# Key spills, values' rows and fold copies moved back, the slot plan spread over two engines, two more waits filled

## The chip, the cores and the metric

The kernel runs on one core of one Trainium2 chip. The metric is the device time of one execution in microseconds; the median of several runs counts. Engines are named as in the profile: PE is TensorE (PEld its weight loads), DVE VectorE, ACT ScalarE, POOL GpSimd, SP SyncE, which here only issues transfers. A q behind the name is the engine's queue issuing a transfer.

## What is computed

A gated cross-attention block and a gated transformer layer with a mixture of experts, for 4 batches of 512 tokens of 256 values, in float32:

```python
x = x + jnp.tanh(g_xattn[0]) * _L0_xattn_ref(ctx_1024, ctx_1024, _layernorm(x, axis=-1), mask, Wv, Wk, Wq, Wo, bo)
x = x + jnp.tanh(g_ffn[0]) * _L0_ffn_ref(_layernorm(x, axis=-1), ln1_w, ln2_w, wqkv, wo, gate_w, w13, w2)
```

The first attention has 16 heads of 16, keys and values from the context with a mask; the second is causal, with 4 key heads and rotary positions. Each ends in a projection. Behind the second, a root-mean-square norm, a gate with a softmax over 8 experts, and for each token its best two experts (`silu(h @ w1.T) * (h @ w3.T)`, then `w2`), weighted and added.

## The kernel before

Two phases, each a block in which every engine has its own instruction queue; semaphores written out by hand order them.

**Attention phase.** Eight units: cross-attention of batches 0 to 3, then causal attention of batches 0 to 3. A unit has 16 steps of four score tiles. In a step TensorE makes scores for the row maxima (L1318), VectorE takes the maxima (L1124); six steps later the scores are made a second time with the maxima as extra rows of the stacked operand (L1337), ScalarE takes the exponentials (L840), and TensorE multiplies with the values (L1357). The maxima reach the stacked operand by SP's transfers (L534). Queries and keys are split into bfloat16 parts, spilled to DRAM (`spill`, L368: `ka_d` for keys, `qa_d` for queries) and loaded again as a stack of 96 rows per head (`stack`, L440). For the first heads of batch 0 `stack_first` (L361) copies the parts inside SBUF instead.

Work beside the units (loads, normalisations, projections, stacking) is given to each engine as named pieces with due steps (`schedule`, L297 on; each engine's own table of pieces stands at its end). An engine takes its pieces strictly in order of the steps, and where two have the same step, in the order of the list. The first entry, `run(-1, ...)`, is the start, before there are scores. SP's pieces of the start: step 4 of `prep_a` is `prep_a_keys` (the first keys' copies, the mask row, the spill of batch 0's keys to `ka_d`), step 7 `prep_a_queries` (the first queries' copies), step 8 the next mask and context and half of the query spill (ScalarE issues the other half), step 9 `stack_a` (waits until the key spill has landed, loads the stacked keys of 12 heads: 1152 KB), step 12 the stacked queries. `load_va` loads `ctx_n`, the context with tokens on partitions. GpSimd copies it into the values' tile `va`, 4 heads at a time (`spread_va`, L629): three of these copies stand at steps 8, 9 and 11 of its queue, ahead of batch 1's mask and key work (`prep_a`, L584 to L608, step 12), the fourth behind. ScalarE's two key roundings of batch 1 (L772, steps 12 and 13) stand in its queue ahead of batch 1's query parts (L786), which VectorE's remainder (L944) and TensorE's second projection (L1230) follow, between the fourth and the fifth score step. In the start TensorE also folds weights (`fold_rest`): VectorE copies three small constants and the folded product.

The end of the phase, for the last batch: statistics (L906, L910), a chain on GpSimd of three short links and a power of -0.5 (L679 to L682), the sum on VectorE (L1064), the normalised rows (`end_b_norm`, L1075), gate product (L1278), router (L1096 to L1112).

**Expert phase.** VectorE works out for each of the 2 x 2048 choices its expert's tile and slot; one-hot tables of tile (`tile_hot`, L1662) and slot (`slot_hot`, L1669) for both choices, and `tile_data`, the tile table times the token tile (on VectorE for choice 0, L1666; on GpSimd for choice 1, L1492) and times the place (ScalarE, L1592), are multiplied on TensorE (L1544, one group of 16 matmuls for each choice) into the list of rows. From it come `tile_expert_i`, `row_in` (L1680) and `row_out` (L1683), each told by `plan_done`. Then 39 tiles of 128 rows: GpSimd gathers rows (L1502), TensorE transposes them (L1561), multiplies them with an expert's weights (L1571: 32 matmuls; L1580: 8), and GpSimd adds the result to the output (L1511).

`keep_busy` (L73) issues matmuls whose result nobody reads, in places where TensorE waits.

Of the kernel before, what the change touches and what calls it, by code (L numbers as in the profile page):

```python
# [18 lines left out]
ALU = mybir.AluOpType  # L19
# [3 lines left out]
B, S, D = 4, 512, 256  # L23
# [3 lines left out]
P = 128  # L27
# [45 lines left out]
def keep_busy(nc, bank, ident, count):  # L73

    ones = ident[:].bitcast(BF16)
    for _ in range(count):
        nc.tensor.matmul(bank, ones[:, 0:P], ones.unsqueeze(1).to_broadcast([P, 2, 2 * P]), start=True, stop=True)

# [28 lines left out]
def attention_phase(nc, a, tanh_g, ln2, ident, route, tables, earlier, tile_prefix, w13, w2, w13_in, w2_in,  # L107
# [5 lines left out]
    with ExitStack() as ctx:  # L113
# [75 lines left out]
        def stacks(c):  # L189
# [72 lines left out]
        base_done, gate_ps, gate_d_done, gate_e_done, gate_done = (sem("base_done"), sem("gate_ps"), sem("gate_d_done"),  # L262
                                                                   sem("gate_e_done"), sem("gate_done"))
        gate_read, router_dve, gate_scaled = sem("gate_read"), sem("router_dve"), sem("gate_scaled")
        base_spilled, normed_spilled = sem("base_spilled"), sem("normed_spilled")
# [21 lines left out]
        def schedule(run, pieces):  # L287


            def beside(*named):  # L290
                out = {}
                for step, name, b in named:
                    for at, f in pieces.get(name, {}).items():
# [4 lines left out]
            run(-1, beside((0, "fold_queries", 0), (0, "load_x", 0), (0, "load_context", 0), (0, "prep_a", 0),  # L298
                           (1, "spill_bias", 0), (1, "load_x", 1), (1, "load_va", 0), (4, "first_keys", 0),
                           (7, "fold_rest", 0), (8, "first_queries", 0), (8, "next_rows", 1), (8, "load_context", 1),  # L300
# [86 lines left out]
        def _(sp):  # L387
# [22 lines left out]
            def prep_a_keys(b):  # L410
                wait(sp, key_done, b + 1)
                if b == 0:

                    stack_first(sp, stacks(0)[1], key_parts, K_PARTS, 0, first_keys_in[0])
                    wait(sp, rows_set, 16 * len(constant_rows))
                    stack_bias(0)
                spill(sp, ka_d[b], key_parts, K_PARTS, ka_spilled)

            def prep_a_queries(b):
                if b == 0:  # L420
                    wait(sp, qa2, NC)
                    stack_first(sp, stacks(0)[0], q_parts, Q_PARTS, 0, first_queries_in[0])
                    return
                spill_bias(b)
                for c in range(NC):
                    wait(sp, qa2, b * NC + c + 1)
                    spill(sp, qa_d[b, :, :, c:c + 1, :], q_parts[:, :, c:c + 1, :], Q_PARTS, qa_spilled)
# [124 lines left out]
        def _(pool):  # L552
# [121 lines left out]
            def end_b(b):  # L674

                tb_chain.begin(b)
                link = tb_chain.link
                wait(pool, tb_stats, b + 1)
                link(nc.gpsimd.tensor_tensor(sc[:, 0, :], mv[:, :, 0], mv[:, :, 0], ALU.mult))  # L679
                link(nc.gpsimd.tensor_tensor(sc[:, 2, :], mv[:, :, 1], sc[:, 0, :], ALU.add))  # L680
                link(nc.gpsimd.tensor_scalar(sc[:, 3, :], sc[:, 2, :], EPS, None, ALU.add))
                nc.gpsimd.tensor_tensor(sc[:, 1, :], sc[:, 3, :], half[:], ALU.pow).then_inc(tb_rstd, 1)  # L682
# [54 lines left out]
        def _(act):  # L737
# [77 lines left out]
            def b_values(b):  # L815
# [3 lines left out]
                nc.scalar.activation(vb[b % VB_BUFS][:, :, :, 0:HD], in_heads, ACT.Copy).then_inc(vb_done, 1)  # L819

            def h2T_0(b):
                wait(act, gate_done, b)
                transposed(tb_t_ps, tb_t, h2T, None, 0)(b)
# [5 lines left out]
            def run(c, beside):  # L829
# [28 lines left out]
                for f, piece in left_over(beside, j):  # L858
# [12 lines left out]
                           8: lambda b: (b_values(b), b_part1(2)(b))},  # L871
                "end_b": {4: h2T_0, 5: transposed(tb_t_ps, tb_t, h2T, None, 1)},
                "router": {1: router}})

        @block.vector
        def _(dve):
# [176 lines left out]
            def end_b_stats(i):  # L1053
                def f(b):
                    if i == 0:
                        tb_chain.begin(b)
                    dve.wait_ge(yb_read, b * 2 + i + 1)
                    moments(tb_chain, z, tb_stats, i)
                return f

# [9 lines left out]
            def end_b_norm(i):  # L1070
                def f(b):
                    wait(dve, tb_rstd, b + 1)
                    wait(dve, normed_spilled, b * 16)
# [42 lines left out]
            def run(c, beside):  # L1116
# [46 lines left out]
            schedule(run, {  # L1163
                "fold_queries": {2.75: fold_queries}, "fold_rest": {1: fold_rest}, "gates": {2: gates},
                "next_rows": {0: prep_a_stats(0), 0.25: prep_a_stats(1), 1.5: prep_a_norm(0), 1.75: prep_a_norm(1)},
# [12 lines left out]
        def _(pe):  # L1178
# [91 lines left out]
            def router(b):  # L1270
# [10 lines left out]
                if b == B - 1:  # L1281
                    keep_busy(nc, q_banks[2], ident, 22)

# [97 lines left out]
def expert_phase(nc, a, tanh_g, ln2, ident, route, tables, earlier, tile_prefix, w13, w2, w13_in, w2_in,  # L1381
# [7 lines left out]
    with ExitStack() as ctx:  # L1389
# [95 lines left out]
        def _(pool):  # L1485
# [8 lines left out]
            pool.wait_ge(weights_spilled, B * 16)  # L1494
            pool.wait_ge(plan_done, 3)

# [8 lines left out]
            def scatter(k, i):  # L1505

                pause(pool, pool_passed, added, k * 16)
                nc.gpsimd.tensor_copy(rows_o[i][:], row_out[:, bass.ds(k, 1)]).then_inc(rows_o_done, 1)
# [16 lines left out]
        def _(pe):  # L1525
# [9 lines left out]

            keep_busy(nc, spare_bank, ident, 45)
            for n in range(PICKS):
                if n % ALL_NT == 0:
                    if n:
                        keep_busy(nc, spare_bank, ident, 6)  # L1540
                    pe.wait_ge((first_told, tile_told)[n // ALL_NT], 1)
                    pe.wait_ge(place_told, CHOICES)
                    pe.wait_ge(hot_done, n // ALL_NT + 1)
                ins = nc.tensor.matmul(slot_bank, slot_hot[:, n, :], tile_data[:, n, :, :].rearrange("p i k -> p (i k)"),  # L1544
                                       start=n == 0, stop=n == PICKS - 1)
            ins.then_inc(slots_ps, 1)
            keep_busy(nc, spare_bank, ident, 23)
            pe.wait_ge(plan_done, 3)
            pe.wait_ge(w2_in, E * 16)
# [4 lines left out]
            def stage(s, i, pair):  # L1554

                down_expert = expert(s - 2) if has(s, 2) else None
                if has(s, 0):
                    wait(pe, gathered[i], (pair + 1) * 16)
                    wait(pe, h_t_done, s)
# [27 lines left out]
        def _(act):  # L1587

            for c in reversed(range(CHOICES)):
                n = slice(c * ALL_NT, (c + 1) * ALL_NT)  # L1590
                act.wait_ge(tile_hot_done, CHOICES - c)
                nc.scalar.activation(tile_data[:, n, 1, :], tile_hot[:, n, :], ACT.Copy,  # L1592
                                     scale=place).then_inc(place_told, 1)
            act.wait_ge(plan_done, 1)
            act.wait_ge(w13_in, E * NC * 16)
# [17 lines left out]
        def _(dve):  # L1613
# [47 lines left out]
            for n in reversed(of_choice):  # L1661
                nc.vector.tensor_tensor(tile_hot[:, n, :], pick_bf[:, 0, n].unsqueeze(2).to_broadcast(wide_tiles),  # L1662
                                        tile_no_bf[:].unsqueeze(1).to_broadcast(wide_tiles),
                                        ALU.is_equal).then_inc(tile_hot_done, 1)
            dve.wait_ge(tile_hot_done, 2)
            nc.vector.tensor_tensor(tile_data[:, of_choice[0], 0, :], tile_hot[:, of_choice[0], :],  # L1666
                                    told_tile[:].unsqueeze(2).to_broadcast(wide_tiles), ALU.mult).then_inc(first_told, 1)
            for n in of_choice:
                nc.vector.tensor_tensor(slot_hot[:, n, :], pick_bf[:, 1, n].unsqueeze(2).to_broadcast(wide_slots),  # L1669
# [136 lines left out]
```

## Time and profile before

| | us |
|---|---|
| median of 3 runs | 815.53 (812.67 to 816.23) |
| the profiled execution | 818.77 |
| its span, from the first instruction to the last | 817.0 |
| PE busy in it | 724.0 (89%) |
| DVE busy | 504.8 (62%) |
| ACT busy | 418.1 (51%) |
| POOL busy | 273.0 (33%) |

A busy share is an average over stages with different limits. The page's slices, its chain of work that ended last, and the trace's rows in order of time say which engine or transfer a stage waits for. A row in order of time gives the start in us from the span's start, the duration in us, engine, line, operation, tiles and shape, how many instructions are merged, and in brackets how long the engine was idle before it and what ended that. The tile name `w` stands for several views of the two expert weight tiles, which hold parts, keys and values during attention.

### The profile page before, as it was taken

What the parts mean: (1) busy time and instruction counts of PE and PEld (TensorE: products, weight loads), DVE (VectorE), ACT (ScalarE), POOL (GpSimd) and SP (SyncE); (2) the same over time, 40 slices, a digit from 0 to 9 for tenths busy, and PEclk for the clock granted to TensorE, in tenths of its full rate; (3) what the DMA queues carried; (4) which work ended last, traced back from release to release, by engine and by line L of the source; (5) the groups of instructions that cost most, each with busy time, mean ns of one, the idle gap of its engine ahead of it and who ended that gap; (6) DMA issues with size and microseconds to landing.
All of it is one profiled execution on the core that took longest, in us unless ns stands there. A gap on an engine that the chain in (4) does not pass through costs nothing. (4 is left out here: it accounts for less than half of the span.)

```text
span 817.0 us, 14154 instructions
## 1 busy us (share of the span) xinstructions
PE 724.0 (89%) x4828; PEld 425.7 (52%) x4829; DVE 504.8 (62%) x956; ACT 418.1 (51%) x836; POOL 273.0 (33%) x367
## 2 busy tenths in 40 slices
PE   6659888889989989989998897998899999999992
PEld 2212222323323323544554553544699999999992
DVE  4458677599889888678677785737433333333330
ACT  2127667466667666656556565531344444444430
POOL 4353245023322412412311101112255555555542
PEclk9758999899999999999999999999999999999996
DMA  7898817412811620633765534241123333232231
GB/s 152 253 294 219 273 42 231 131 53 59 232 67 23 181 69 2 177 97 102 234 170 177 129 106 130 79 156 53 27 40 47 51 50 45 48 52 46 46 40 19
DMA packets 48942, 89.92 MB, mean 110 GB/s; under 512 B 9575, under 2 KB 34155, under 8 KB 47727
## 3 DMA queue, kind: packets, MB, share of 16 engines
q1 hardware_dynamic: 36266, 64.42, 27.1%
q0 software_dynamic: 11136, 23.17, 13.4%
q10 hardware_dynamic: 1492, 1.70, 1.0%
q8 instruction: 28, 0.46, 0.2%
q14 instruction: 20, 0.16, 0.1%
HBM read 54.07 MB, written 34.15 MB: 108 GB/s over the span
## 5 line engine op out<-in xcount | busy, mean ns | idle before, releaser
L840 ACT ACTIVATE probs<-score_k 128x512 f32<-128x512 f32 (+3 forms) x512 | 245.8, 512 | 177.9 <-PE score_k L1337 89.4
L1124 DVE TENSOR_REDUCE neg_max<-score_q 128x2 f32<-128x1024 f32 (+3 forms) x256 | 256.7, 1016 | 97.7 <-PE score_q L1318 50.3
L1337 PE MATMUL score_k<-w 99*128 99x512 bf16 (+3 forms) x384 | 140.9, 367 | 28.3 <-DMA w<-max_rows 21.1
L1318 PE MATMUL score_q<-w 97*128 97x512 bf16 (+3 forms) x384 | 143.3, 381 | 8.1 <-DVE neg_max L1124 7.4
L1571 PE MATMUL up<-h_t,up_weights 128*128 128x128 f32 x1248 | 147.4, 277 | 0.0
L1571 PEld LDWEIGHTS up<-h_t,up_weights 128*128 128x128 f32 x1248 | 144.1, 194 | 0.1
L1318 PEld LDWEIGHTS score_q<-w 97*128 97x128 bf16 x384 | 38.3, 101 | 117.1 <-DVE neg_max L1124 63.1
L1699 DVE TENSOR_TENSOR g_t<-up,silu 128x512 f32<-128x512 f32 x39 | 27.0, 692 | 102.5 <-ACT silu L1608 102.5
L1602 ACT ACTIVATE up_weights<-w 128x2048 f32 x39 | 74.4, 1911 | 17.2 <-issue 7.8
L1608 ACT ACTIVATE silu<-up 128x512 f32<-128x512 f32 x39 | 23.3, 597 | 111.7 <-PE up L1571 111.7
L1337 PEld LDWEIGHTS score_k<-w 99*128 99x128 bf16 x384 | 38.0, 99 | 80.4 <-ACT probs L840 29.1
L1511 POOL DMA_INDIRECT out<-y,rows_o x39 | 62.2, 1594 | 50.4 <-DVE y L1705 49.5
L1580 PE MATMUL y_bank<-w,g_t 128*128 x312 | 73.7, 380 | 0.0
L1357 PE MATMUL pv<-probs,w 128*32 128x512 f32 x512 | 72.8, 642 | 0.0
L721 POOL TENSOR_TENSOR packed<-turned,rec 128x256 f32<-128x256 f32 x32 | 21.1, 661 | 126.2 <-DVE rec L1150 126.1
L1580 PEld LDWEIGHTS y_bank<-w,g_t 128*128 128x128 f32 x312 | 56.3, 190 | 6.2 <-issue 0.2
L1321 PE MATMUL score_q<-mask_qk,ident_bf 128*128 128x128 bf16 x256 | 56.8, 222 | 0.0
L1341 PE MATMUL score_k<-mask_kq,ident_bf 128*128 128x128 bf16 x256 | 56.5, 222 | 0.0
L1502 POOL DMA_INDIRECT h<-normed_d,rows_i x39 | 39.5, 1012 | 31.3 <-POOL rows_i L1500 31.3
L1357 PE MATMUL pv<-probs,vb 128*32 128x128 f32 (+3 forms) x512 | 48.9, 454 | 0.4 <-ACT probs L840 0.4
L1337 PE MATMUL score_k<-qb_stack,kb_stack 99*128 99x512 bf16 (+3 forms) x128 | 39.1, 311 | 10.0 <-DMA qb_stack<-max_rows 8.7
L1318 PE MATMUL score_q<-kb_stack,qb_stack 97*128 97x128 bf16 (+3 forms) x128 | 39.6, 310 | 2.4 <-DVE neg_max L1124 2.4
(204 smaller groups left out, 857.0 us busy)
## 6 DMA issues: line engine op xcount, KB each, us to landing
w<-in_w POOLq DMA_DIRECT2D x24, 512.0 KB, 4.8
w<-ka_d SPq DMA_DIRECT2D x3, 1536.0 KB, 11.8
w<-qa_d SPq DMA_DIRECT2D x3, 1536.0 KB, 9.6
x<-in_x SPq DMA_DIRECT2D x8, 512.0 KB, 7.4
ka_d<-w SPq DMA_DIRECT2D x4, 768.0 KB, 7.4
qb_d<-w SPq DMA_DIRECT2D x8, 384.0 KB, 3.1
w<-qb_d SPq DMA_DIRECT2D x2, 1536.0 KB
qb_stack<-qb_d SPq DMA_DIRECT2D x2, 1536.0 KB, 9.9
```

The costliest lines, as they stand in the source:

```text
L840: nc.scalar.activation(probs[:, e % PT_QUADS, i, q0:S], score_k[n % SK_BUFS][:, q0:S], ACT.Exp, scale=SCALE[is_b(cc)]).then_inc(exp_done, 1)
L1124: nc.vector.tensor_reduce(neg_max[:, h // GH, (h - 1) % GH * NT + t:h % GH * NT + t + 1:NT], score_q[pair % SQ_PAIRS][:, :, 0:width], AX.X ...
L1318: ins = nc.tensor.matmul(bank[:, 0:width], stacks(c)[0][0:ROWS_MAX, h, t * P:(t + 1) * P], stacks(c)[1][0:ROWS_MAX, kv(c, h), 0:width], st ...
L1321: ins = nc.tensor.matmul(bank[:, width - P:width], ident_bf[:], mask_qk[:], start=False, stop=True)
L1337: ins = nc.tensor.matmul(score_k[n % SK_BUFS][:, q0:S], stacks(cc)[1][0:ROWS_EXP, kv(cc, h), kt * P:(kt + 1) * P], stacks(cc)[0][0:ROWS_EX ...
L1341: ins = nc.tensor.matmul(score_k[n % SK_BUFS][:, q0:q0 + P], ident_bf[:], mask_kq[:], start=False, stop=True)
L1357: ins = nc.tensor.matmul(pv[STRIP * h:STRIP * (h + 1), q0:S], (vb[(cc - B) % VB_BUFS] if is_b(cc) else va)[:, kt, kv(cc, g * GH + h), :], ...
L1502: nc.gpsimd.indirect_dma_start(h[i][:], None, normed_d[:], bass.IndirectOffsetOnAxis(rows_i[i][:], 0)).then_inc(gathered[i], 16)
L1511: nc.gpsimd.indirect_dma_start(a["out"], bass.IndirectOffsetOnAxis(rows_o[i][:], 0), y[i][:], None, compute_op=ALU.add).then_inc(added, 16)
L1571: ins = nc.tensor.matmul(bank[:, f, :], up_weights[:, 1 - i, c, w * FF + f * P:w * FF + (f + 1) * P], h_t[:, 1 - i, c, :], start=c == 0, s ...
L1580: ins = nc.tensor.matmul(y_bank[i][:], g_t[:, i, f, :], w2[:, down_expert, f, :], start=f == 0, stop=f == NF - 1)
L1602: nc.scalar.activation(up_weights[:, i, :, :], w13[:, bass.ds(e, 1), :, :].squeeze(1), ACT.Copy).then_inc(up_weights_done, 1)
```

## The change

- SP: the spill of batch 0's keys goes behind the first queries' copies; the load of `ctx_n` for batch 0 goes from step 1 to step 10 of the start, behind the load of the stacked keys.
- VectorE, start: the fold copies go half a step back, behind the statistics of batch 1.
- Last batch, end of attention: square and sum of the statistics are made on VectorE instead of GpSimd, and the normalised rows on ScalarE instead of VectorE.
- Plan: the product of tile table and token tile for choice 0 goes from one VectorE instruction to 16 ScalarE instructions; choice 1 goes first on VectorE (slot table) and TensorE; GpSimd's gathers and TensorE wait for two plan results, not three, and the first scatter for the third.
- `keep_busy`: 18 instead of 22 behind the gate product, 40 instead of 45 and 24 instead of 23 in the plan; 12 new ones of half the width before the second tile's transposes.

```diff
-                           (1, "spill_bias", 0), (1, "load_x", 1), (1, "load_va", 0), (4, "first_keys", 0),
+                           (1, "spill_bias", 0), (1, "load_x", 1), (10, "load_va", 0), (4, "first_keys", 0),
...
             def prep_a_keys(b):
...
-                spill(sp, ka_d[b], key_parts, K_PARTS, ka_spilled)
+                if b:
+                    spill(sp, ka_d[b], key_parts, K_PARTS, ka_spilled)
             def prep_a_queries(b):
                 if b == 0:
                     wait(sp, qa2, NC)
                     stack_first(sp, stacks(0)[0], q_parts, Q_PARTS, 0, first_queries_in[0])
+                    spill(sp, ka_d[0], key_parts, K_PARTS, ka_spilled)
                     return
...
-                link(nc.gpsimd.tensor_tensor(sc[:, 0, :], mv[:, :, 0], mv[:, :, 0], ALU.mult))
-                link(nc.gpsimd.tensor_tensor(sc[:, 2, :], mv[:, :, 1], sc[:, 0, :], ALU.add))
-                link(nc.gpsimd.tensor_scalar(sc[:, 3, :], sc[:, 2, :], EPS, None, ALU.add))
+                if b < B - 1:
+                    link(nc.gpsimd.tensor_tensor(sc[:, 0, :], mv[:, :, 0], mv[:, :, 0], ALU.mult))
+                    link(nc.gpsimd.tensor_tensor(sc[:, 2, :], mv[:, :, 1], sc[:, 0, :], ALU.add))
+                    link(nc.gpsimd.tensor_scalar(sc[:, 3, :], sc[:, 2, :], EPS, None, ALU.add))
+                else:
+                    wait(pool, tb_var, 1)
...
+            def last_norm(b):
+                if b == B - 1:
+                    wait(act, tb_rstd, b + 1)
+                    wait(act, normed_spilled, b * 16)
+                    for t in range(NT):
+                        ins = nc.scalar.activation(norm[:, t, :], z[:, t, :], ACT.Copy, scale=sc[:, 1, t:t + 1])
+                    ins.then_inc(tb_norm, 1)
...
+                    if b == B - 1 and i == 1:
+                        dve.wait_ge(tb_stats, B)
+                        nc.vector.tensor_tensor(sc[:, 0, :], mv[:, :, 0], mv[:, :, 0], ALU.mult).then_inc(tb_square, 1)
+                        dve.wait_ge(tb_square, 1)
+                        nc.vector.scalar_tensor_tensor(sc[:, 3, :], sc[:, 0, :], EPS, mv[:, :, 1], ALU.add,
+                                                       ALU.add).then_inc(tb_var, 1)
...
-                "fold_queries": {2.75: fold_queries}, "fold_rest": {1: fold_rest}, "gates": {2: gates},
+                "fold_queries": {2.75: fold_queries}, "fold_rest": {1.5: fold_rest}, "gates": {2: gates},
...
-            pool.wait_ge(plan_done, 3)
+            pool.wait_ge(plan_done, 2)
...
             def scatter(k, i):
+                if isinstance(k, int) and k == 0:
+                    pool.wait_ge(plan_done, 3)
...
-            for n in range(PICKS):
+            for k in range(PICKS):
+                n = (k + ALL_NT) % PICKS
...
-            pe.wait_ge(plan_done, 3)
+            pe.wait_ge(plan_done, 2)
...
                 if has(s, 0):
+                    if isinstance(s, int) and s == 1:
+                        keep_busy(nc, y_bank[1][:].rearrange("p (i n) -> p i n", i=1), ident, 12)
                     wait(pe, gathered[i], (pair + 1) * 16)
...
+            for n in range(ALL_NT):
+                ins = nc.scalar.activation(tile_data[:, n, 0, :], tile_hot[:, n, :], ACT.Copy, scale=float(n))
+            ins.then_inc(first_told, 1)
...
-            dve.wait_ge(tile_hot_done, 2)
-            nc.vector.tensor_tensor(tile_data[:, of_choice[0], 0, :], tile_hot[:, of_choice[0], :],
-                                    told_tile[:].unsqueeze(2).to_broadcast(wide_tiles), ALU.mult).then_inc(first_told, 1)
-            for n in of_choice:
+            for n in reversed(of_choice):
```

## Rows read from the trace of the kernel before

**Rows 1.** In order of time, ScalarE and TensorE, 44 to 62 us.

```profile
44.99 0.60 ACT L786 ACTIVATE w<-side 128x512 bf16<-128x512 f32 x1 [0.52 <-DMA qa_d<-w]
46.96 2.07 PE L1230 MATMUL side<-w,fold_qk 128*128 128x512 f32 x2 [1.06 <-DVE w L944]
49.49 1.89 PE L1318 MATMUL score_q<-w 97*128 97x512 bf16 x4 [0.46 <-DMA w<-qa_d]
61.20 0.61 PE L1337 MATMUL score_k<-w 99*128 99x512 bf16 x1 [5.71 <-DMA w<-max_rows]
```

**Rows 2.** In order of time, SP's issues of transfers, first keys and first maxima.

```profile
17.34 3.84 SPq L361 DMA_DIRECT2D w<-w  x6
...
53.59 1.18 SPq L534 DMA_DIRECT2D w<-max_rows  x2
```

**Rows 3.** Stretches: length, busy time of each engine, granted clock, DMA share, GB/s.

```profile
34.00:45.00 11.00, 10.12 (x23) 2.95 (x22) 7.07 (x6) 2.72 (x4) 7.01 (x5) 0.50 0.92 299
...
50.00:61.00 11.00, 4.06 (x9) 0.56 (x7) 5.49 (x7) 1.78 (x6) 3.76 (x3) 0.50 1.03 358
```

**Rows 4.** In order of time, GpSimd, 30 to 47 us.

```profile
30.33 1.20 POOL L629 COPY w<-ctx_n 128x256 f32<-128x256 f32 x3
35.49 1.94 POOL L584 TENSOR_SCALAR w<-w 128x512 f32<-128x512 int32 x1 [3.96 <-DMA w<-in_mask]
...
44.54 2.12 POOL L603 TENSOR_TENSOR w<-key_res,w 128x1024 bf16<-128x1024 f32 x1 [1.17 <-ACT w L772]
```

**Rows 5.** The page's transfers: issuer, how many, KB each, median us to landing.

```profile
ka_d<-w SPq DMA_DIRECT2D x4, 768.0 KB, 7.4
qb_d<-w SPq DMA_DIRECT2D x8, 384.0 KB, 3.1
```

**Rows 6.** The transfers issued from 33.3 to 34 us, the same columns.

```profile
w<-ka_d SPq DMA_DIRECT2D x1, 1152.0 KB, 10.0
```

**Rows 7.** In order of time, the end of attention, 554 to 558 us.

```profile
554.13 1.95 PE L1278 MATMUL side<-w_gate,ctx_n 128*128 128x8 f32 x16 [0.15 <-ACT ctx_n L760]
...
555.15 1.04 POOL L682 TENSOR_TENSOR sc<-sc,half 128x4 f32<-128x4 f32 x1
555.94 4.91 PE L77 MATMUL score_q<-ident 128*128 128x512 bf16 x22
...
557.28 0.18 DVE L1096 TENSOR_TENSOR lg<-side,sc 128x32 f32<-128x32 f32 x1
```

**Rows 8.** Groups by line and shape, ScalarE: busy us, mean ns of one.

```profile
L854 ACT ACTIVATE max_rows<-max_blocks 32x32 bf16<-32x32 bf16 x128 | 28.6, 224 | 4.4 <-DVE max_blocks L1137 3.2
```

**Rows 9.** In order of time, the plan, 569 to 579 us.

```profile
569.30 0.80 DVE L1662 TENSOR_TENSOR tile_hot<-pick_bf,tile_no_bf 128x624 bf16<-128x624 bf16 x1
569.41 1.54 ACT L1592 ACTIVATE tile_data<-tile_hot,slot_tables 128x624 bf16<-128x624 bf16 x2 [10.34 <-DVE tile_hot L1662]
569.53 1.66 POOL L1492 TENSOR_TENSOR tile_data<-tile_hot,told_tile 128x624 bf16<-128x624 bf16 x1 [7.22 <-DVE tile_hot L1662]
...
570.13 1.72 DVE L1666 TENSOR_TENSOR tile_data<-tile_hot,told_tile 128x624 bf16<-128x624 bf16 x1
...
576.40 0.75 PE L1544 MATMUL up<-tile_data,slot_hot 128*128 128x78 bf16 x16 [0.16 <-DVE slot_hot L1669]
...
577.79 0.18 DVE L1680 TENSOR_SCALAR row_in<-slots 128x39 int32<-128x39 f32 x1
...
578.39 0.18 DVE L1683 TENSOR_SCALAR row_out<-slots 128x39 int32<-128x39 f32 x1
```

**Rows 10.** Stretches at the first expert tile, the columns of rows 3.

```profile
582.30:585.70 3.40, 1.38 (x11) 1.18 (x12) 1.06 (x6) 0.99 (x1) 1.22 (x3) 1.00 0.14 40
585.70:589.10 3.40, 3.40 (x19) 3.40 (x18) 0.28 (x2) 0.00 (x0) 1.71 (x3) 0.50 0.24 56
```

**Rows 11.** The chain that ended last, the first two tiles' products.

```profile
585.17 5.20 PE up L1571 x32
590.59 3.57 PE up L1571 x32
```

More of the change, by code:

```diff
@@ L75, in keep_busy @@
     ones = ident[:].bitcast(BF16)
+    copies = bank.shape[-1] // (2 * P) if len(bank.shape) == 2 else 1
     for _ in range(count):
-        nc.tensor.matmul(bank, ones[:, 0:P], ones.unsqueeze(1).to_broadcast([P, 2, 2 * P]), start=True, stop=True)
+        nc.tensor.matmul(bank, ones[:, 0:P], ones.unsqueeze(1).to_broadcast([P, copies, 2 * P]), start=True, stop=True)
 def build(nc, a):
@@ L263, in attention_phase @@
                                                                    sem("gate_e_done"), sem("gate_done"))
+        tb_square, tb_var = sem("tb_square"), sem("tb_var")
         gate_read, router_dve, gate_scaled = sem("gate_read"), sem("router_dve"), sem("gate_scaled")
@@ L871, in _ @@
                            8: lambda b: (b_values(b), b_part1(2)(b))},
-                "end_b": {4: h2T_0, 5: transposed(tb_t_ps, tb_t, h2T, None, 1)},
+                "end_b": {4: h2T_0, 5: transposed(tb_t_ps, tb_t, h2T, None, 1), 5.5: last_norm},
                 "router": {1: router}})
@@ L1071, in f @@
                 def f(b):
+                    if b == B - 1:
+                        return
                     wait(dve, tb_rstd, b + 1)
@@ L1281, in router @@
                 if b == B - 1:
-                    keep_busy(nc, q_banks[2], ident, 22)
+                    keep_busy(nc, q_banks[2], ident, 18)
             def kv(c, h):
@@ L1534, in _ @@
             nc.tensor.matmul(count_bank, totals[:], tile_prefix[:, P:], start=True, stop=True).then_inc(rank_ps, 1)
-            keep_busy(nc, spare_bank, ident, 45)
-            for n in range(PICKS):
+            keep_busy(nc, spare_bank, ident, 40)
+            for k in range(PICKS):
+                n = (k + ALL_NT) % PICKS
                 if n % ALL_NT == 0:
-                    if n:
+                    if k:
                         keep_busy(nc, spare_bank, ident, 6)
                     pe.wait_ge((first_told, tile_told)[n // ALL_NT], 1)
-                    pe.wait_ge(place_told, CHOICES)
-                    pe.wait_ge(hot_done, n // ALL_NT + 1)
+                    pe.wait_ge(place_told, k // ALL_NT + 1)
+                    pe.wait_ge(hot_done, k // ALL_NT + 1)
                 ins = nc.tensor.matmul(slot_bank, slot_hot[:, n, :], tile_data[:, n, :, :].rearrange("p i k -> p (i k)"),
-                                       start=n == 0, stop=n == PICKS - 1)
+                                       start=k == 0, stop=k == PICKS - 1)
             ins.then_inc(slots_ps, 1)
-            keep_busy(nc, spare_bank, ident, 23)
-            pe.wait_ge(plan_done, 3)
+            keep_busy(nc, spare_bank, ident, 24)
+            pe.wait_ge(plan_done, 2)
             pe.wait_ge(w2_in, E * 16)
```

## Prediction

> **What bounds the kernel now.** I read the chain that ended last first: from 585 us to the end it is TensorE alone, one expert tile after another, and no line of that loop is edited. So the change can only act on how early that loop starts, and at which clock. Ahead of it, I read the page's slices for stretches where no engine is near full: the first 61 us, and the stretch from about 553 to 585 us (the last statistics, the router, the plan, the first gathers). In the time-ordered rows of these two I looked for who waited last.
>
> In the first stretch three things end almost together. ScalarE's first query part of batch 1 starts at 44.99, held by the query spill for only 0.52 us [rows 1]; TensorE's scores of the fifth step start at 49.49, 0.46 us behind a load [rows 1]; and the first pass-two score matmul starts at 61.20, after 5.71 us of waiting for the maxima rows, which SP had issued at 53.59 [rows 1, 2]. Those rows stood behind other transfers: the queues moved 358 GB/s from 50 to 61, against 299 from 34 to 45 [rows 3]. From there on the units run one after another, so a delay at 61.20 is a delay of the end.
>
> **The start, part by part.** The statistics of batch 1 go ahead of the fold copies on VectorE, and SP's copies of the first queries go ahead of three key spills; both bring the first four score steps forward. I cost this at nothing, because the fifth step does not follow the fourth alone: TensorE's queue holds two projections of batch 1 between them, and their input goes through GpSimd. If that cover were gone, these two edits would be worth up to the waits named above.
>
> The edit that counts is the load of the values' rows (ctx_n), now issued on SP after the load of the stacked keys. What waits for it: GpSimd's three copies of ctx_n stand in its queue ahead of batch 1's key work. They ran from 30.33 to 31.53, and then GpSimd was idle until the mask arrived and began at 35.49 [rows 4]. So ctx_n may land as late as 34.3 for free; each us beyond delays batch 1's mask, its key remainders, and ScalarE, whose in-order queue holds both key rounds ahead of the query part at 44.99.
>
> When does it land? Two ways, call the time T.
> By bytes: SP's six copies of the first keys took 3.84 us to issue, 0.64 each [rows 2]. The six of the queries then run from about 21.9 to 25.7, and the spill follows. From there to the end of ctx_n the rings carry 1536 KB of key spill, 768 of mask and context, 1536 of query spill, 1152 of stacked keys and 512 of ctx_n: 5504 KB, 5.64 MB. At 358 and 299 GB/s [rows 3] that is 15.7 to 18.9 us. A lightly loaded 384 KB store landed in 3.1 us [rows 5], of which 1.1 is its bytes at 358 GB/s, so 2.0 is fixed. T is 25.7 + 2.0 + 15.7 to 18.9 = 43.4 to 46.6, if all flows without a pause.
> By landings: the last of the spills is issued at about 27.5, and such a spill took 7.4 [rows 5]; SP must see it landed, so the stacked keys go out near 34.9. They took 10.0 to land [rows 6], part of it behind transfers that would now be further along: with a third of that off, 41.6, in full 44.9; ctx_n's 0.52 MB adds 1.5: T = 43.1 to 46.4. The spill, freed of its crowd, may save 2 us of this, so I keep 41.5 as the low end. I take T = 44.5.
>
> GpSimd's key work then starts at T + 1.3 = 45.8, not 35.49: 10.3 us late. ScalarE was free for the query part 8.98 us after GpSimd's start (44.99 less the wait of 0.52) [rows 1, 4], so now at 54.8. Then 0.60 for it, some 0.75 on VectorE, and the second projection (2.07, [rows 1]): the fifth score step starts at about 58.2, not 49.49. From that step to the issue of the maxima took 53.59 - 49.49 = 4.1, so 62.3.
> Queued ahead of them: batch 1's key spill (issued when GpSimd ends, 46.66 + 10.3 = 57.0 [rows 4]) and the next mask and context, 2304 KB or 2.36 MB, 6.6 us at 358 GB/s. They end near 57.0 + 2.0 + 6.6 = 65.6; the maxima land some 0.4 later, at 66.0. Without a queue it would be 62.3 + 2.0 = 64.3. So pass two starts 3.1 to 4.8 us late; I take **+4.8**, as the spill is issued so shortly before. For other T it moves one for one: nothing lost at T = 39.7, 1.8 at 41.5, 6.9 at 46.6. It is only half of the 10.3 because the backlog that made TensorE wait 5.71 has drained by then.
>
> **The end of attention.** The last normalisation leaves VectorE for ScalarE, and three of GpSimd's links become two short ones on VectorE. VectorE's router began at 557.28, behind that normalisation [rows 7]. What else it needs is the gate product, which ends at 554.13 + 1.95 = 556.08, and the root, which ended at 555.15 + 1.04 = 556.19 [rows 7] and comes no later with fewer links. So the router starts between 556.15 and 556.25: **-1.1**, or -1.0 if the root comes no earlier. ScalarE's four scaled copies (0.4 us each, an estimate between its 0.22 of 32 columns [rows 8] and the 0.60 of 512 [rows 1]) end under the router's first half, and ScalarE's next work is the router's exponential. If they ended behind it, each us would count.
>
> **The plan.** VectorE loses the product of L1666: 1.72 us [rows 9]. But the same engine built a table of the same size in 0.80, and L1666 ended 0.66 after GpSimd's own product (569.53 + 1.66 = 571.19): 0.92 of it looks like being held. The first slot table now stands in that place, so I give it the same hold: the saving is 1.72 - 0.92 = **-0.8** (1.72 if the slow instruction was slow by itself, 0.66 if the hold lasts to 571.19).
> The Trainium skill, "SBUF — State Buffer", section "Who interferes with whom", says the same against the change: a VectorE instruction with two SBUF inputs and a GpSimd instruction that reads SBUF exclude one another for the length of whichever began first. By it the saving is 0.66; without it 1.72.
> ScalarE takes that product over as 16 small instructions: at 0.224 each [rows 8] 3.6 us, behind its two table copies, which end at 570.95 [rows 9]: 574.6. The second slot table, which released TensorE's second group at 576.40 [rows 9], is now there at about 575.4, later than 574.6, so ScalarE's work is hidden by 0.8; at 0.30 each it would cost 0.4.
> GpSimd and TensorE go on after the second of the plan's three results: L1680 instead of L1683, 578.39 - 577.79 = **-0.6** [rows 9]. The scatter, which now waits for the third, comes after a whole tile's work.
> The fillers are cut by 4 and 5 and lengthened by 1, to fit; they price at nothing while TensorE waits for others.
>
> **The first expert tile.** Twelve fillers of half width go between the first two transposes. From 582.3 to 585.7 TensorE was busy 1.38 of 3.40 us, and then stood at half clock (0.50, 1.2 GHz) from 585.7 to 589.1 [rows 10]; the first 32 products took 5.20 against 3.57 for the next [rows 11]. With the wait filled and the other filler ending where the first gather lands, I expect the clock to stay: **-1.6**. The gather of the third tile moves with the plan, so it doesn't take its place. If the clock falls anyway it is 0. The fillers themselves: 22 wide ones took 4.91 us [rows 7], 0.22 each, so twelve of half the width some 1.3, which fits the 3.40 - 1.38 = 2.0 us of idle time there; at the wide ones' price, 2.7, they would cost 0.7.
>
> **Sum.** Start +4.8; end -1.1 - 0.8 - 0.6 - 1.6 = -4.1; together +0.7. On the profiled execution (818.77, its span 817.0) that is 819.5; on the median of 815.53, 3.2 below it, **816.2**. About 0.5%, 4.1 us, is what a measurement here can tell from no change, so the forecast is no change.
>
> **The rivals.**
> A: ctx_n is on time. If rings don't hold it behind the stacked keys, T is below 36, GpSimd is not delayed, and the start gains what its waits leave: the 0.5 at 44.99 and up to 2.5 of the 5.71 from an earlier, emptier queue. With -4.1 that is -5 to -7: 809.5. For it: the queues went from 299 to 358 GB/s when they were fed without a pause [rows 3]; against it: the load is issued last, and 5.64 MB go with it. Chance 0.13.
> B: slower. ctx_n lands later still, because ring time is lost while SP waits for the spill to land and the stacked keys go slowly. It decides from T = 39.7 + 4.1 + 4.1 = 47.9; at T = 49 the start costs 9.3, in all +5.2: 820.7. For it: the 5.64 MB were summed without a pause; also a clock that stays low adds 1.6 to it. Chance 0.23.
> C: the clock falls all the same and the fillers cost their upper price, with the rest as forecast: +0.7 + 1.6 + 0.7 = +3.0, 818.5, still no change. Chance 0.1.
> Forecast: 0.54.
>
> **How the numbers follow.** Faster is A, 0.13, with 0.02 from early ends of T in the forecast: 0.15. Slower is B and a little of C: 0.25. Same: 0.60. The range takes T from 41.5 (+1.8 - 4.1, 813.2) to 46.6 (+6.9 - 4.1, 818.3), and reaches toward A and B: 811 to 821.
>
> **What would show it.** GpSimd's first copy of ctx_n at 44 to 45 and its mask step behind it; ScalarE's query part near 55; pass two near 66. The router's first instruction directly behind the gate product; the first slot table lasting about 3.1 us, the second 2.2; the third plan result after the first gather's start; 32 products in 3.6 us at a clock of 1.0. The forecast is wrong if GpSimd's copies start before 40 (faster) or after 48 (slower).

## The result and the profile after

| | before | after |
|---|---|---|
| median of 20 runs, us | 817.91 (812.67 to 821.17) | 822.51 (817.83 to 832.49) |
| ratio, 95% interval | | 1.0065 (1.0045 to 1.0085) |
| the profiled execution, its span | 818.77, 817.0 | 820.27, 818.5 |
| PE, DVE busy, us | 724.0, 504.8 | 714.2, 503.0 |
| ACT, POOL busy, us | 418.1, 273.0 | 421.7, 272.1 |

The change makes the kernel slower, by 0.0065 x 817.91 = 5.3 us (3.7 to 7.0); the ratio is taken from the runs in the fast state, which leaves out the 832.49. The forecast was no change, 816.2, or +0.7 us; the median lies 1.5 above the top of the range. Part of that is the base: three runs gave 815.53, twenty give 817.91, and 1.0065 x 815.53 = 820.8 would lie inside. But 5.3 us are more than the 4.1 that the forecast called no change, and what came is rival B.

The kernel after in order of time (columns as in the rows of before): first the start, then the end of attention and the plan.

```profile
34.68 1.06 SPq L444 DMA_DIRECT2D w<-ka_d  x1
35.78 1.03 SPq L487 DMA_DIRECT2D ctx_n<-in_ctx_n  x1
...
49.80 1.09 POOL L633 COPY w<-ctx_n 128x256 f32<-128x256 f32 x3 [22.32 <-DMA ctx_n<-in_ctx_n]
50.85 1.94 POOL L588 TENSOR_SCALAR w<-w 128x512 f32<-128x512 int32 x1
...
59.72 0.58 ACT L793 ACTIVATE w<-side 128x512 bf16<-128x512 f32 x1
...
61.08 2.07 PE L1253 MATMUL side<-w,fold_qk 128*128 128x512 f32 x2 [19.89 <-DVE w L959]
...
62.95 1.91 PE L1341 MATMUL score_q<-w 97*128 97x512 bf16 x4
...
67.35 1.19 SPq L538 DMA_DIRECT2D w<-max_rows  x2
...
71.46 0.61 PE L1360 MATMUL score_k<-w 99*128 99x512 bf16 x1 [2.21 <-DMA w<-max_rows]
...
559.60 1.42 POOL L689 TENSOR_TENSOR sc<-sc,half 128x4 f32<-128x4 f32 x1 [7.50 <-DVE sc L1078]
559.80 1.95 PE L1301 MATMUL side<-w_gate,ctx_n 128*128 128x8 f32 x16
...
561.79 0.19 DVE L1119 TENSOR_TENSOR lg<-side,sc 128x32 f32<-128x32 f32 x1 [1.01 <-PE side L1301]
...
573.92 1.66 POOL L1515 TENSOR_TENSOR tile_data<-tile_hot,told_tile 128x624 bf16<-128x624 bf16 x1 [7.09 <-DVE tile_hot L1693]
...
575.25 2.09 ACT L1623 ACTIVATE tile_data<-tile_hot 128x39 bf16<-128x39 bf16 x16
...
580.07 0.75 PE L1570 MATMUL up<-tile_data,slot_hot 128*128 128x78 bf16 x16 [0.16 <-DVE slot_hot L1697]
...
582.06 0.18 DVE L1711 TENSOR_SCALAR row_out<-slots 128x39 int32<-128x39 f32 x1
```

The same kernel's transfers issued from 24 to 36 us (issuer, how many, KB each, us to landing):

```profile
w<-ka_d SPq DMA_DIRECT2D x1, 1152.0 KB, 12.6
...
ctx_n<-in_ctx_n SPq DMA_DIRECT2D x1, 512.0 KB, 14.0
```

Its stretches, the columns of [rows 3]:

```profile
34.00:41.00 7.00, 5.90 (x12) 1.66 (x12) 5.67 (x6) 0.00 (x0) 0.00 (x0) 0.57 1.09 381
...
41.00:50.00 9.00, 0.19 (x1) 0.00 (x0) 0.60 (x1) 0.00 (x0) 0.20 (x1) 0.50 1.01 216
```

The slot tables by tile (ns min/median/max, first and last start), and the first two tiles' products in the chain that ended last:

```profile
L1697 DVE TENSOR_TENSOR slot_hot<-pick_bf,slot_no_bf x2: 2279/2798/3318, 574.4 to 577.6; 128x2048 bf16<-128x2048 bf16 x2
```

```profile
588.20 3.57 PE up L1599 x32
591.99 3.57 PE up L1599 x32
```

What to see. The stacked keys are issued at 34.68, where I had put them (34.9). But ctx_n, issued next, takes 14.0 us and lands at 49.8. GpSimd's three copies, which ran at 30.33 before [rows 4], have waited 22.32 us for it; the mask step follows directly, then ScalarE, the second projection (TensorE waited 19.89 us for it), the fifth score step (62.95 for 49.49 [rows 1]), the maxima (67.35 for 53.59 [rows 2]) and pass two, the second making of the scores, at 71.46 for 61.20 [rows 1]: **10.26 late**. From 41 to 50 us no engine does anything worth naming.

The root's power ends at 561.02, before the gate product, and the router follows that directly. ScalarE's sixteen copies end at 577.34, before the second slot group at 580.07, and the third plan result (582.06) has nobody waiting. The end gives back what was forecast, step by step, in this pair of executions ([rows 7, 9, 11] for before):

| from, to | before | after | difference | forecast |
|---|---|---|---|---|
| gate product's start, router | 3.15 | 1.99 | -1.16 | -1.1 |
| router, second slot group | 19.12 | 18.28 | -0.84 | -0.8 |
| second slot group, first tile's products | 8.77 | 8.13 | -0.64 | -0.6 |
| first, second tile's products | 5.42 | 3.79 | -1.63 | -1.6 |

The profiled executions differ by only 1.5 us. From pass two to the gate product this one of after took 488.34 us and that of before 492.93, with nothing edited between. Over this pair and the kernels below, the seven executions that start pass two near 60 or 61 took 490.2 to 496.5 there (mean 492.9), the five that start it at 68 or later 488.1 to 494.8 (mean 490.6). Some 2 us of a late start may be regained on the way; with such spreads that isn't settled, so the parts are priced by times.

### The profile page after: what moved, and what is told of

Same layout as the page of the kernel before. It is cut to its first block and busy times, and to the rows that moved or that the text cites. A ratio compares the mean times of both kernels' runs of the same rounds, so it can differ in the third digit from the quotient of the medians.

```text
span 818.5 us, 14176 instructions
## 1 busy us (share of the span) xinstructions
PE 714.2 (87%) x4832; PEld 422.8 (52%) x4833; DVE 503.0 (61%) x953; ACT 421.7 (52%) x856; POOL 272.1 (33%) x364
## 5 line engine op out<-in xcount | busy, mean ns | idle before, releaser
L1341 PE MATMUL score_q<-w 97*128 97x512 bf16 (+3 forms) x384 | 140.4, 373 | 9.7 <-DVE neg_max L1147 9.4
L1599 PE MATMUL up<-h_t,up_weights 128*128 128x128 f32 x1248 | 145.7, 275 | 0.0
L1380 PE MATMUL pv<-probs,w 128*32 128x512 f32 x512 | 69.9, 619 | 0.0
```

What stands on the lines that cost most here:

```text
L1341: ins = nc.tensor.matmul(bank[:, 0:width], stacks(c)[0][0:ROWS_MAX, h, t * P:(t + 1) * P], stacks(c)[1][0:ROWS_MAX, kv(c, h), 0:width], st ...
L1380: ins = nc.tensor.matmul(pv[STRIP * h:STRIP * (h + 1), q0:S], (vb[(cc - B) % VB_BUFS] if is_b(cc) else va)[:, kt, kv(cc, g * GH + h), :], ...
L1599: ins = nc.tensor.matmul(bank[:, f, :], up_weights[:, 1 - i, c, w * FF + f * P:w * FF + (f + 1) * P], h_t[:, 1 - i, c, :], start=c == 0, s ...
```

## The experiments

Theory: the load of ctx_n is what costs, through GpSimd's in-order queue; the end saves about what was forecast. Rivals: the moved key spill costs (the stacked keys come later), or the end has turned into a loss.

**e1, load early again** (the kernel after, one entry put back; 12 runs).

```diff
-                           (1, "spill_bias", 0), (1, "load_x", 1), (10, "load_va", 0), (4, "first_keys", 0),
+                           (1, "spill_bias", 0), (1, "load_x", 1), (1, "load_va", 0), (4, "first_keys", 0),
```

> The changed kernel with one part undone: the load of ctx_n stands at step 1 of SP's queue again. Theory (the late load holds GpSimd's three copies, and with them batch 1's key work): the copies start near 30 us, ScalarE's query part of batch 1 near 45, pass two at 61 or a little before; the end keeps its gain of about 4.2, so some 813.5 with before at 817.9. Rival (the key spill, which now stands behind the first queries, delays the stacked keys and so all that follows): pass two stays at 66 or later, time 820 or more.

813.61 against 816.02 of before, ratio 0.9966 (0.9931 to 1.0002). In order of time:

```profile
27.57 1.20 POOL L633 COPY w<-ctx_n 128x256 f32<-128x256 f32 x3
...
36.15 1.94 POOL L588 TENSOR_SCALAR w<-w 128x512 f32<-128x512 int32 x1 [7.38 <-DMA w<-in_mask]
...
59.88 0.61 PE L1360 MATMUL score_k<-w 99*128 99x512 bf16 x1 [5.33 <-DMA w<-max_rows]
```

The copies end long before the mask is there, as before, and pass two starts at 59.88. One entry of a list carries the loss: by the two ratios to before, 1.0065 / 0.9966 = 1.0099, or 8.1 us.

**e2, copies late** (the kernel after, GpSimd's copies behind batch 1's key work; 12 runs).

```diff
-                           (11, "first_spill", 0), (8, "spread_va", 0), (9, "stack_a", 0), (12, "next_keys", 1)))
+                           (11, "first_spill", 0), (13, "spread_va", 0), (9, "stack_a", 0), (12, "next_keys", 1)))
```

> The changed kernel with the load of ctx_n as late as in it, but GpSimd's four copies of ctx_n five steps later, behind batch 1's key work. Theory (GpSimd's order turns a late load into a delay): the load lands near 49 as before, yet the query part starts near 45 and pass two at 61 or before; time near 813.5, as with the early load. Rival (the transfers themselves are late: 0.5 MB more stand ahead of what TensorE needs): pass two at 66 to 71, time 820 to 823.

815.48, ratio 0.9991 (0.9964 to 1.0018). In order of time:

```profile
35.42 1.94 POOL L588 TENSOR_SCALAR w<-w 128x512 f32<-128x512 int32 x1 [7.92 <-DMA w<-in_mask]
...
47.04 0.60 ACT L793 ACTIVATE w<-side 128x512 bf16<-128x512 f32 x1 [2.65 <-DMA qa_d<-w]
48.66 1.43 POOL L633 COPY w<-ctx_n 128x256 f32<-128x256 f32 x4
...
63.17 0.61 PE L1360 MATMUL score_k<-w 99*128 99x512 bf16 x1 [4.97 <-DMA w<-max_rows]
```

ctx_n is still loaded behind the stacked keys and lands at 34.12 + 12.5 = 46.6, but no key work is queued behind its copies: pass two is 2.0 late, where it is 7.4 to 10.3 late in the executions that keep GpSimd's order (table below). So 5 to 8 us are the order of GpSimd's queue; by the two ratios, 1.0065 / 0.9991 = 1.0074, 6.0 us. The other 2 are transport, as the rival said in part: ScalarE's query part now waits 2.65 us for the query spill, against 0.52 [rows 1].

**e3, the end alone, and e4, the start alone** (the kernel before, with one or the other half of the diff; 12 runs of e3, only six of e4).

Of e3, and of e4 (its key spill and fold copies as in e11, below):

```diff
-            pool.wait_ge(plan_done, 3)
+            pool.wait_ge(plan_done, 2)
...
-            pe.wait_ge(plan_done, 3)
+            pe.wait_ge(plan_done, 2)
```

```diff
-                           (1, "spill_bias", 0), (1, "load_x", 1), (1, "load_va", 0), (4, "first_keys", 0),
+                           (1, "spill_bias", 0), (1, "load_x", 1), (10, "load_va", 0), (4, "first_keys", 0),
```

> The kernel before with the end of the change alone (statistics and normalisation moved, plan spread, fillers); the start is that of before. Theory: the end is worth what its terms said, 4.1 to 4.3 us: 813.7 with before at 817.9, and a clock of 1.0 at the first expert tile. Rival (the end gains only its 1.1 + 0.8 + 0.6, the clock falls all the same): 815.4.

> The kernel before with the start of the change alone (key spill, load of ctx_n, fold copies). Theory: the start costs the measured difference plus what the end gives back, 4.6 + 4.2 = 8.8: 826.7 with before at 817.9; pass two near 71. Rival (the 10 us at pass two are given back by later waits, and the rest of the change gained less): 822 to 823.

e3 815.28, ratio 0.9967 (0.9931 to 1.0003); e4 825.13, ratio 1.012 (1.0072 to 1.0167), both against 816.02. The start costs 9.8 us (5.9 to 13.6); the end saves 2.7 in e3 (between 5.6 saved and 0.2 lost), and 1.0065 / 1.012, 4.4 us, between e4 and the full change. e4 in order of time, and its chain:

```profile
49.69 1.09 POOL L631 COPY w<-ctx_n 128x256 f32<-128x256 f32 x3 [22.56 <-DMA ctx_n<-in_ctx_n]
...
71.34 0.61 PE L1339 MATMUL score_k<-w 99*128 99x512 bf16 x1 [2.20 <-DMA w<-max_rows]
```

```profile
590.52 5.20 PE up L1573 x32
```

The start goes as in the full change, so the end has not turned into a loss, and the first tile's products run at half clock, as in before [rows 11]. The 2.7 of e3 lies nearer to its rival's 2.5 than to the 4.2 of the theory, though its first tile ran at full clock in the trace (3.74 us); the interval holds both, and nothing too.

**e8, the load just ahead of the stacked keys** (the kernel after; one execution).

```diff
-                           (1, "spill_bias", 0), (1, "load_x", 1), (10, "load_va", 0), (4, "first_keys", 0),
+                           (1, "spill_bias", 0), (1, "load_x", 1), (9, "load_va", 0), (4, "first_keys", 0),
```

> The changed kernel with the load of ctx_n one step earlier, directly ahead of the load of the stacked keys (1152 KB) on SP. Theory (ctx_n landed at 49.7 because the stacked keys and the queue around them move at about 216 GB/s, not at the 299 to 358 of the sum): without the stacked keys ahead of it, it lands at 40 to 43, and GpSimd's copies follow at once; pass two at 62 to 64. Rival (ctx_n lands late because SP issues it late, behind the wait for the key spill): it would land at 46 or later, and pass two near 68.

812.52. In order of time, and the transfer:

```profile
33.10 0.79 SPq L487 DMA_DIRECT2D ctx_n<-in_ctx_n  x1
...
41.59 1.09 POOL L633 COPY w<-ctx_n 128x256 f32<-128x256 f32 x3 [14.12 <-DMA ctx_n<-in_ctx_n]
...
63.30 0.61 PE L1360 MATMUL score_k<-w 99*128 99x512 bf16 x1 [2.25 <-DMA w<-max_rows]
```

```profile
ctx_n<-in_ctx_n SPq DMA_DIRECT2D x1, 512.0 KB, 8.4
```

One place earlier in SP's order takes the load from 14.0 to 8.4 us and pass two from 10.3 late to 2.1. The time of issue doesn't explain it: in e12, below, ctx_n was issued at 34.22, 1.1 us later than here, and GpSimd's copies started 5.3 us later (46.91). It is the stacked keys ahead of it that make it late.

**e5, e12, e10 and e9, the fillers before the second tile.** e5 and e12 are the same kernel, the one after without the twelve; e10 is e1 without them; e9 is the kernel before with only them. One execution each.

```diff
-                    if isinstance(s, int) and s == 1:
-                        keep_busy(nc, y_bank[1][:].rearrange("p (i n) -> p i n", i=1), ident, 12)
```

> The changed kernel without the twelve fillers ahead of the second tile's transposes. Theory (the wait between the transposes lets the clock fall): a stretch at half clock begins near the first 32 products, which take 5.4 us instead of 3.74, as before the change. Rival (the plan's other filler, which now ends where the first gather lands, is enough): 3.74 and no such stretch.

> The kernel before with nothing but the twelve fillers of half width ahead of the second tile's transposes. Theory (the wait between the two transposes lets the clock fall, and filling it is enough): no stretch at half clock at the first 32 products, which take 3.74 us and not 5.37. Rival (the first gap, between the plan's filler and the first gather, is enough to make it fall): 5.37 and a stretch at half clock, as before.

> The changed kernel with the early load of ctx_n and without the twelve fillers: a second look at the clock without them, at another moment. If the plan's filler alone keeps the clock, the first 32 products take 3.74 us again; if the look without fillers fell well by its moment only, some of these looks show 5.4 and a stretch at half clock there.

> The changed kernel without the twelve fillers, looked at once more. As for the look with the early load: 3.74 us if the plan's filler is enough, 5.4 in some looks if not.

e5 825.12, e12 821.74, e10 812.07, e9 816.42; single times of kernels whose runs spread by 8 us and more tell nothing here, so their first tile is read. In the chain of e12, in that of e10, and in order of time in e9:

```profile
589.81 3.57 PE up L1597 x32
```

```profile
580.10 3.57 PE up L1597 x32
```

```profile
583.80 3.74 PE L1574 MATMUL up<-h_t,up_weights 128*128 128x128 f32 x32
```

All are at full clock, and e5 too. (In order of time the products of e4's first tile, at half clock, last 5.37.) So the fillers were not needed in the three executions of the new plan without them, and the gain of 1.6 can't be given to them. From the gate product to the second tile's products the old plan took 588.28 - 552.86 = 35.42 us with the fillers (e9) and 34.83 without (e11, below, also at full clock): there they cost 0.6. The new plan took 32.19 with them (after) and 32.27 without (e12), so its gain is not the fillers' doing.

**e6, no product on GpSimd** (the kernel after, its other table product on ScalarE too, 32 small instructions; one execution).

```diff
-            nc.gpsimd.tensor_tensor(tile_data[:, n, 0, :], tile_hot[:, n, :],
-                                    told_tile[:].unsqueeze(2).to_broadcast(wide_tiles), ALU.mult).then_inc(tile_told, 1)
...
+            for c, told in ((1, tile_told), (0, first_told)):
+                for n in range(ALL_NT):
+                    at = c * ALL_NT + n
+                    ins = nc.scalar.activation(tile_data[:, at, 0, :], tile_hot[:, at, :], ACT.Copy, scale=float(n))
+                ins.then_inc(told, 1)
```

> The changed kernel with GpSimd's product of tile table and token tile given to ScalarE too, as 16 more small instructions. Theory (the first slot table is held by GpSimd's product): the first slot table takes 2.28 us instead of 3.32, as the second. ScalarE's 32 instructions of 0.13 us then end last, so TensorE's second group comes only some 0.5 us earlier against the tile tables. Rival (the first slot table is slow for another reason, its place behind the tile tables): 3.3 us as before.

819.26. The slot tables by tile:

```profile
L1693 DVE TENSOR_TENSOR slot_hot<-pick_bf,slot_no_bf x2: 2284/2286/2287, 574.2 to 576.4; 128x2048 bf16<-128x2048 bf16 x2
```

Both tables take 2.28: the first one's 3.32 in the kernel after was 1.04 of being held by GpSimd's product.

**e11, key spill and fold copies alone** (the kernel before with two of the three start edits; 12 runs).

```diff
-                spill(sp, ka_d[b], key_parts, K_PARTS, ka_spilled)
+                if b:
+                    spill(sp, ka_d[b], key_parts, K_PARTS, ka_spilled)
...
+                    spill(sp, ka_d[0], key_parts, K_PARTS, ka_spilled)
...
-                "fold_queries": {2.75: fold_queries}, "fold_rest": {1: fold_rest}, "gates": {2: gates},
+                "fold_queries": {2.75: fold_queries}, "fold_rest": {1.5: fold_rest}, "gates": {2: gates},
```

> The kernel before with two of the start's three edits: key spill behind the first queries, fold copies behind the statistics; ctx_n and the whole end as before. Theory (these two only bring the first scores forward, and the fifth step hangs on batch 1's key work): first scores 4 to 5 us earlier, pass two at 60 to 61, time within 2 us of before. Rival (they carry the gain that the late load hides): pass two at 57 or before, 4 us faster.

816.25 against 818.42, ratio 0.9975 (0.9953 to 0.9997). In order of time, stretches at the first tile, and its chain:

```profile
60.92 0.61 PE L1339 MATMUL score_k<-w 99*128 99x512 bf16 x1 [5.19 <-DMA w<-max_rows]
```

```profile
584.40:587.80 3.40, 1.31 (x10) 1.11 (x11) 0.99 (x5) 1.07 (x1) 1.33 (x3) 1.00 0.14 40
```

```profile
587.33 3.57 PE up L1573 x32
```

The key spill costs nothing, and that rival falls. The ratio even gives a gain of 2.0 us (0.2 to 3.8); pass two moves by 0.28 only, so where it comes from isn't shown. TensorE was as idle at the first tile as in before (1.31 of 3.40 us, against 1.38 [rows 10]), and yet the clock stayed.

**e7, a version of my own** (e1, with e6's plan and batch 1's mask and context loaded earlier; 12 runs).

```diff
-                           (7, "fold_rest", 0), (8, "first_queries", 0), (8, "next_rows", 1), (8, "load_context", 1),
+                           (7, "fold_rest", 0), (8, "first_queries", 0), (8, "next_rows", 1), (5, "load_context", 1),
```

> A version meant to beat both: ctx_n at step 1 again, GpSimd's product on ScalarE, and SP's load of batch 1's mask and context at step 5, ahead of the first queries' copies, since GpSimd waits for that mask in the kernel with the early load (7.4 us, to 36.2). Theory: batch 1's key work starts near 30 us, ScalarE's query part is held by the query spill alone (42 instead of 45), pass two near 58; with the end's 4.2 and 0.5, time 810 to 812 with before at 816 to 818. Rival (the 768 KB ahead of the first queries delay the first scores and the stacks by as much): 813 to 815, as with the early load.

810.88 against 816.44, ratio **0.9945 (0.9916 to 0.9975)**, faster than both kernels. Pass two in order of time:

```profile
59.30 0.61 PE L1360 MATMUL score_k<-w 99*128 99x512 bf16 x1 [4.66 <-DMA w<-max_rows]
```

It starts only 0.6 earlier than in e1: the first query part now waits 4.12 us for the query spill. Its interval overlaps e1's, so what the early context adds isn't told apart from the rest.

## Where the prediction was right and where it was wrong

**The path was right.** ctx_n, GpSimd's copies, batch 1's key work, ScalarE, the fifth score step, the maxima, pass two: each was late in this order. The rule that the start loses T - 39.7, with T read at GpSimd's first copy, held within 0.5 us in every kernel with that chain:

| kernel | T | T - 39.7 | pass two after 61.20 |
|---|---|---|---|
| after | 49.80 | 10.1 | 10.26 |
| e4 | 49.69 | 10.0 | 10.14 |
| e6 | 48.47 | 8.8 | 9.23 |
| e5 | 47.60 | 7.9 | 8.25 |
| e12 | 46.91 | 7.2 | 7.41 |
| e8 | 41.59 | 1.9 | 2.10 |

**The step that failed is T**, "By landings" and "By bytes" alike: 44.5 taken, 46.6 as the upper end, 49.8 measured, and 46.9 at the earliest of the five executions with this start. The mis-sized term is the landing of the stacked keys. I took a third off their 10.0 us [rows 6] for an emptier queue, so 6.7 to 10.0. They took 8.4 to 10.0 where ctx_n was not issued next to them and the stacked queries came after they had landed (before, e3, e7, e9, e10, e11), and 11.6 to 13.4 with ctx_n issued just behind or just ahead of them (after, e2, e4, e5, e6, e12; e8). My 1.5 for ctx_n behind them came out at 1.3 to 2.5. In the profiled execution 34.68 + 12.6 + 2.5 = 49.8 stands in place of 34.9 + 6.7 to 10.0 + 1.5. The sum by bytes failed in its rate and in its bytes: from 25.7 to 49.8 the queues moved 276 GB/s on average, not 299 to 358, and so 6.65 MB, not 5.64. It had left out the stacked queries (1152 KB, issued at 41.10), and the slow part came late: 216 GB/s from 41 to 50.

**Rival B** named both its cause (the stacked keys go slowly) and its point (47.9); by the rule T = 49.8 gives a start of 10.1 and in all +6.0, against 5.3 measured. The profiled execution is the latest of the five with this start; their mean T of 48.5 gives a start of 8.8, and with an end of -4.1 to -2.5 in all +4.7 to +6.3. Two of the five lie below 47.9. B's chance, 0.23, was too low, since nothing in [rows 3, 6] showed those queues at a high rate with only such loads left.

**The two first edits of the start** I had put at nothing. They cost nothing, but e11's ratio gives a gain of 2.0 us (0.2 to 3.8) that the sum did not have and no row explains.

**The end** was right in its three steps of -1.1, -0.8 and -0.6, and ScalarE's work stayed hidden. For the hold I took 0.92, and e6 shows 1.04; the slot tables started 1.76 sooner behind the tile tables, and another 0.12 was won ahead of these, which makes the 0.84. So the product and the hold alone gave 0.72, between my 0.80 and the 0.66 of a hold to the end of GpSimd's product. The Trainium skill's rule from "SBUF — State Buffer", section "Who interferes with whom", that a VectorE instruction with two SBUF inputs waits out a GpSimd instruction that reads SBUF, agrees: GpSimd's product ran until 573.92 + 1.66 = 575.58, 1.18 into the table that began at 574.40 and was held for 1.04.

**The clock's -1.6 was a reading of one execution, taken for a property of the kernel.** The first tile ran at half clock in two executions without the fillers (before, e4), at full clock in four others without them (e5, e10, e11, e12), and at full clock in all eight with them (after, e1, e2, e3, e6, e7, e8, e9). Two of the three executions of the old plan without fillers fell, none of the three of the new plan. What the fillers give in the median wasn't measured apart; it is at most 1.6. Where the clock stayed, the old end took 34.83 us from the gate product to the second tile's products (e11) and the new one 32.27 (e12): 2.6, the three sure steps, near the 2.7 of e3.

## What to carry to other kernels

A load that is moved back takes along everything that stands in order behind its first reader, so look first at what that engine does next, and move the reader too (e2). A landing read from a trace holds for what was under way beside it there: the stacked keys' 10.0 us became 11.6 to 13.4 with one more load beside them. One slot in the issuing order was worth 5 to 8 us of pass two here (e8 against the rest of the table). A clock dip is worth what it costs times how often it comes, and one trace doesn't tell how often.

## What the runs showed that I had not expected

- The queues can be busy and slow: 381 GB/s at a share of 1.09 from 34 to 41 us of the kernel after, and 216 at 1.01 from 41 to 50. The stacked keys, ctx_n and, from 41.10, the stacked queries were under way there; in e12, where those queries were issued only at 47.19, it was 213 at 0.99 from 41 to 43. The stacks are 96 rows, on partitions 0 to 95. The Trainium skill, "SBUF — State Buffer", section "Door 1: The DMA port swizzle", says that a transfer's rate hangs on which of 16 ports of 27.2 GB/s its partitions reach, with partitions 0 to 63 on one half of them and 64 to 127 on the other; by it such a load ends on half of the ports, an estimate of 8 x 27.2 = 218 GB/s. The 216 fit that, though ctx_n, on all 128 partitions, moved beside them. No run put the stack on other partitions, so the cause is not shown.
- Loads issued close together on one queue landed later: the stacked keys' 8.4 to 10.0 us became 11.6 to 13.4 with ctx_n behind them, 11.6 with ctx_n just ahead (e8), and 12.1 in e1, where the stacked queries were issued behind them at 41.77.
- The same start put ctx_n's landing anywhere from 46.9 to 49.8 us, a spread as wide as half of the change's effect.
- Sixteen ScalarE copies of 128x39 took 2.09 us together, one every 0.13, though each lasts 0.22 in its own row: they overlap, so the 0.224 that I had taken was the length of one and not its price.
- TensorE idle for the same share of the same place kept its clock in one execution (1.31 of 3.40 us busy, 2.4 GHz after it, e11) and lost it in another (1.38 of 3.40, then 1.2 GHz [rows 10]). That wait alone doesn't decide; what does wasn't found.
